# Patch embedding: turns two tiles behind the products, and a first tile of patches in two loads

## What was changed

The first tile's patches come by two loads of 256 tokens each, and each load has a semaphore of its own; the products of the first half of tile 0 wait only for the first. TensorE's loop is written out, and the turns of tile t-2 stand behind the products of tile t. The wait for the row constants moves from behind the products of tile 0 to behind those of tile 1. Behind the last products, the turns of tile 5 now come before the merge; those of tiles 6 and 7 stay where they were.

```diff
-        patch_in = [sem("patches_in0"), sem("patches_in1")]
+        patch_in, patch_half = [sem("patches_in0"), sem("patches_in1")], sem("first_patches_half_in")
...
-            load_patches(0, 0)
+            for n, done in enumerate((patch_half, patch_in[0])):
+                sp.dma_start(patches[:, 0, :, 2 * P * n:2 * P * n + 2 * P], d["patches"][0:1]
+                             .rearrange("o p c n -> (o p) c n")[:, :, 2 * P * n:2 * P * n + 2 * P]).then_inc(done, 16)
...
-            def embed_mm(t, b, i):
-                pe.wait_ge(patch_in[b], 16 * (i + 1))
+            def embed_mm(t, b):
+                pe.wait_ge(patch_half if t == 0 else patch_in[b], 16 * (t // 2 + 1))
                 pe.wait_ge(em_raw.sem, em_raw.recycled(t))
                 for j in range(BPT):
+                    if t == 0 and j == BPT // 2:
+                        pe.wait_ge(patch_in[0], 16)
...
-            embed_mm(0, 0, 0)
-            pe.wait_ge(late_in, 64)
-            with pe.Fori(0, NT // 2 - 1) as i:
-                embed_mm(2 * i + 1, 1, i)
-                embed_tr(2 * i, 0)
-                embed_mm(2 * i + 2, 0, i + 1)
-                embed_tr(2 * i + 1, 1)
-            embed_mm(last, 1, NT // 2 - 1)
+            for t in range(NT):
+                embed_mm(t, t % 2)
+                if t == 1:
+                    pe.wait_ge(late_in, 64)
+                if t >= 2:
+                    embed_tr(t - 2, t % 2)
```

## The computation

```python
xp = input.reshape(B, C, H // P, P, W // P, P)
x = jnp.einsum('bchpwq,dcpq->bhwd', xp, patch_w) + patch_b   # 768 -> 192
x = x.reshape(B, -1, D)
x = _layernorm(x, ln_g, ln_b)
x = x + _sinusoidal_pe(N, D)
identity = x
x = ff(x)                      # the first feed-forward
...
```

## Baseline

| | before |
|---|---|
| median of 3 runs | 1366.3 us (1366.18 to 1366.97) |
| profiled execution: own time | 1370.06 us |
| profiled execution: span | 1368.3 us |
| mean granted TensorE clock | 0.967 |
| busy TensorE, VectorE, ScalarE, GpSimd | 1259.9, 583.2, 581.2, 495.3 us |
| embedding products (line 655) busy | 70.7 us |

### Its profile

The page is one execution under the profiler, slowest core; times in us unless marked ns, Lnnn a source line. Parts: engine busy times, 40 slices in busy tenths (PEclk is TensorE's granted clock), DMA queues, the critical chain, the costliest instruction groups (busy, mean ns, idle before and its releaser), DMA issues.

```text
span 1368.3 us, 21718 instructions
## 1 busy us (share of the span) xinstructions
PE 1259.9 (92%) x7106; PEld 925.3 (68%) x7106; DVE 583.2 (43%) x1475; ACT 581.2 (42%) x1180; POOL 495.3 (36%) x414
## 2 busy tenths in 40 slices
PE   5989997799998999999899999999999999999980
PEld 5977886455654688888787888886555555555550
DVE  3573553455655466577727322222222222222224
ACT  0115553455564455544543322223444444444433
POOL 1343443767562244323024576000333333333330
PEclk9999998899999999999999999999999999999995
DMA  9390000000000200000000544504222222222226
GB/s 314 133 270 18 1 1 0 0 1 1 0 0 1 86 0 0 1 1 1 2 1 12 201 160 156 150 25 168 42 41 41 40 41 42 41 42 42 41 24 187
DMA packets 55759, 79.66 MB, mean 58 GB/s; under 512 B 5472, under 2 KB 49792, under 8 KB 52480
## 3 DMA queue, kind: packets, MB, share of 16 engines
q1 hardware_dynamic: 38528, 56.58, 13.3%
q0 software_dynamic: 14624, 14.36, 7.0%
q10 hardware_dynamic: 2528, 7.62, 1.7%
HBM read 50.03 MB, written 28.51 MB: 57 GB/s over the span
## 4 chain that ended last, share of the span: by engine, by line
PE 67%; issue 5%; DVE 4%; ACT 3%; DMA 1%; POOL 1%; ACTq 0%; SPq 0%; POOLq 0%; DVEq 0%
PE PS L1065 10%; PE PS L1122 10%; PE PS L1144 9%; PE PS L1130 6%; PE PS L1076 6%; PE PS L713 4%; PE PS L793 3%; PE PS L1137 3%; PE PS L725 2%; PE PS L766 2%; PE PS L728 2%; PE PS L834 2%; PE PS L815 2%; PE PS L802 1%; PE PS L776 1%
## 5 line engine op out<-in xcount | busy, mean ns | idle before, releaser
L2203 POOL DMA_INDIRECT acc_rows<-mem x79 | 123.0, 1557 | 360.8 <-DVE mem L1978 188.7
L1969 DVE TENSOR_TENSOR mem<-mem,PS 128x512 f32<-128x512 f32 x79 | 54.3, 688 | 286.3 <-ACT mem L1477 286.3
L1122 PE MATMUL PS<-mem 128*128 x316 | 161.8, 593 | 0.9 <-ACT mem L1467 0.9
L1065 PE MATMUL PS<-rows_split,shared_split 128*128 128x512 f32 x640 | 162.2, 402 | 0.0
L1144 PEld LDWEIGHTS PS<-mem 128*128 128x128 f32 x632 | 100.5, 189 | 60.1 <-issue 60.1
L1065 PEld LDWEIGHTS PS<-rows_split,shared_split 128*128 128x128 f32 x640 | 118.4, 188 | 21.5
L713 PE MATMUL PS<-x_split,ff_split 128*128 128x512 f32 x480 | 129.3, 401 | 2.1 <-issue 2.1
L1607 DVE TENSOR_TENSOR ff_inner<-mem,ff_inner 128x512 fp32r<-128x512 f32 x96 | 78.9, 822 | 109.1 <-ACT ff_inner L1241 108.9
L1144 PE MATMUL PS<-mem 128*128 x632 | 123.8, 339 | 0.8 <-ACT mem L1472 0.8
L1472 ACT COPY mem<-PS 128x512 f32<-128x512 f32 x79 | 46.2, 585 | 169.6 <-PE PS L1137 169.6
L713 PEld LDWEIGHTS PS<-x_split,ff_split 128*128 128x128 f32 x480 | 91.1, 190 | 24.8 <-issue 3.2
(11 more groups left out here) (294 smaller groups left out, 2216.8 us busy)
## 6 DMA issues: line engine op xcount, KB each, us to landing
mem<-in_experts SPq DMA_DIRECT2D x12, 1152.0 KB, 9.9
mem<-in_patches SPq DMA_DIRECT2D x8, 1536.0 KB, 7.4
sorted_rows<-mem SPq DMA_DIRECT2D x1, 7742.0 KB, 33.1
mem<-sorted_rows SPq DMA_DIRECT2D x79, 98.0 KB, 1.9
mem<-in_experts ACTq DMA_DIRECT2D x4, 1152.0 KB, 9.4
acc_rows<-mem SPq DMA_DIRECT2D x8, 384.0 KB, 3.2
mem<-acc_rows SPq DMA_DIRECT2D x8, 384.0 KB, 6.9
out_dram<-mem SPq DMA_DIRECT2D x8, 384.0 KB, 2.6
```

Of the source, the lines that this page charges most:

```text
L1065: mm = pe.matmul(PS[:, 2 + 2 * (m % 2) + g, :], shs[:, w, g, P * m:P * m + P], sx[:, b, x, :], start=i == 0, stop=i == 4)
L1122: pe.matmul(PS[:, 2 * g + b, :], exT[:, b, 0, :], mem[:, bass.ds(w + MI * g, MI)], start=True, stop=False)
L2203: pool.indirect_dma_start(ACC, bass.IndirectOffsetOnAxis(ap=tokidx[:, b:b + 1], axis=0), ey[:, b, :], None, compute_op=ALU.add).then_inc(e ...
```

## A guess before measuring

TensorE was taken to bound the stage through waits at the turns; gains summed to 19 us at most, with VectorE the next limit, leaving 15 us less: 1351.3 us, between 1346.5 and 1358.0.

## Timing with the edit

About level: a run takes 0.36% less time than it did.

| | before | after |
|---|---|---|
| median of 6 runs | 1366.95 us (1366.18 to 1370.94) | 1362.07 us (1360.83 to 1366.30) |
| profiled execution: own time, span | 1370.06, 1368.3 us | 1366.30, 1364.5 us |
| mean granted TensorE clock | 0.967 | 0.966 |

The ratio is 0.9964, with a 95% interval of 0.9947 to 0.9982: faster by 4.9 us, where 15 were predicted. On a second chip it was 0.9984 (0.9971 to 0.9997, 12 runs against 29), 2.6 us by the medians.

What follows compares the result with a forecast made beforehand.

Steps and rivals of the forecast that it cites:

- The later turns take away nearly all of the 12.6 us of waits: TensorE's four waits for GpSimd's tokens at a tile's turns, 12.6 us in all, nearly all go away.
- Both tiles at half clock go back to 8 us: Two tiles' products, 10.10 us each behind waits, return to 7.97 us at full clock: another 4.2 us, nearly all saved.
- The half load starts TensorE 2.4 us earlier: At the start, TensorE begins products about 2.4 us before 8.9 us, estimated from bytes of weights and half tile.
- VectorE's chain from tile 4 on: 11.9, 8.0 and 8 us: VectorE's first step for tile 4 near 54 us; then 11.9, 8.0 and 8 us to tile 7, near 82 us.
- the sum of 19: Gains from turn waits, half-clock tiles and half load: 19 us at most, not all reaching the end.
- The last turns come near 98 us: At the stage's end, the last turns come near 98 us in place of 113.3.
- Patches asked for too soon, as the way to a slower kernel: Gaps of 3.6 us before six tiles, clock at half: about 1382 us; chance of slower by over 0.2%: 0.03.
- What follows moves forward as a whole: Everything behind the last turns keeps its order and comes 15 us sooner, ending at 1351.3 us.

## Afterwards

### Why the direction was right and the size wrong

The kernel became faster by 4.9 us, not by the 15 forecast, mainly because TensorE, freed from its waits at the turns (the transposes of a tile's tokens), ran into the patches of tile 2, which stood behind ScalarE's weight loads. That wait is 5.3 us, and it leaves the clock at a half, so tile 2's products take 10.4 us in place of 8.0. With the first patches in one load, the weights held back until the patches of tiles 2, 3 and 4 were in, and ScalarE's exponential moved ahead of them, the kernel took 1357.2 us, 8.0 us under the same kernel without the last two edits and 10 us under the kernel before on that chip; the exponential alone brought no more than the later turns had (ratio 0.998 to the kernel before, as with the whole first load and the later turns only). So some 5 of the 15 us stay missing even without tile 2's wait: in that kernel's trace the last turns come 2.4 us behind the forecast, with the merge 3 us longer than before (below); the rest is open.

- *The later turns take away nearly all of the 12.6 us of waits.* Right: 4.0 us are left, in one place that the forecast named, where it had some 5 us (tile 6's turns).
- *Both tiles at half clock go back to 8 us.* Half right: the late tile does, but the early one, tile 2, only changes what it waits for. This is the main step that failed. The sum took tile 2's products to follow tile 1's at once. It nowhere set down when its patches were in: about 31.5 us before, while tile 1 ends at 27.6. The wait at the turns, which lasted until 32.6 us, had covered this second one.
- *The half load starts TensorE 2.4 us earlier.* Wrong. It cuts each partition's 12 KB into rows of 1 KB, which came in at 271 GB/s where the whole load ran at 405, so TensorE started at 9.3 us, against 8.9; over the four traces with these half loads it started at 7.8 to 9.3, over those with the whole load at 8.5 to 8.9. The first tile was whole 2.5 us later, ScalarE issued its weight loads from 11.3 to 25.6 us in place of 8.8 to 20.1, and VectorE, which waits for the exponential behind them, began at 27.95 in place of 22.44 us. In the old order this cost 4.1 us (1371.4 us with the half loads alone). In the new order tile 2's wait hides it: with the halves cut into rows of 6 KB VectorE began at 22.4 us again, and the kernel took 1362.8 us, against 1363.5 for the change on that chip. It hides it narrowly: in the kernel with the merge moved ahead, VectorE began at 30.4 us, and it was VectorE that released tile 2, 0.5 us behind its patches.
- *VectorE's chain from tile 4 on: 11.9, 8.0 and 8 us.* Right: 11.9, 7.9 and 8.4. Its start was off: its first step for tile 4 came at 62.0 us in place of 54, and those 8 us are the gap and the slow products of tile 2 (5.3 and 2.5). With the weights held back it came out as forecast, 53.1 us for tile 4 and 81.4 for tile 7 (forecast 82), though TensorE there began at 8.9 us; so the 2.4 us of the half load, counted in the sum of 19, cost the forecast end nothing.
- *The last turns come near 98 us.* They came at 109.3 and, in the second trace, 107.4. Of the 11.3 us missing in the first, 8 are tile 2's. The other 3 are the merge (products of weights of the second attention, ahead of the feed-forward), 9.2 us at a clock of 0.50, where before it ran from 102.7 to 108.9, 6.2 us. The forecast named a lower clock there and put no price on it. Its cause is open: with the merge put ahead of tile 6's turns, and so of the 4 us wait, it still ran at 0.50.
- *Patches asked for too soon, as the way to a slower kernel.* The right mechanism, at one tile instead of six; as a certain cost at tile 2 it belonged in the sum.
- *What follows moves forward as a whole.* In the traces it does, within about 2 us: from the last turns to the end the ten traces have 1252.4 to 1256.6 us. The last turns moved by 4.1 us in the first pair of traces and by 5.2 in the second, the medians by 4.9 and 2.6. The two traces of the kernel before were of executions 3.1 and 4.2 us over their medians, the first of the changed kernel 4.2 over, the second at it; so up to four of the predicted 15 us may be of a slow execution alone, and that was not settled. The executions of the kernel before on the second chip reach from 1361.1 us, at a mean granted clock of 0.973, to 1370.0 at 0.967, and both traces are from the low end (0.967 and 0.968). Over all of them the changed kernel was granted less there, 0.9668 in the mean of 12 against 0.9689 of 29; as an estimate, 0.0021 of 1366 us is 2.9 us, about the price of the merge at half clock, though no trace ties the two together.

### What to carry to other kernels

When a wait is taken away, ask of the engine's next input when it is there, by its landing time in the trace before: a load that nobody waits for may already be later than the new schedule wants it. Loads of another engine's queue that are issued early can hold the DMA engines for nine microseconds, as from 16 to 25 us here, so what is needed first has to be issued first, and the rest held back by a semaphore. Cut a load along the dimension that keeps its rows long: cut into rows of 1 KB, the first half came hardly sooner here than the whole (7.8 to 9.3 us against 8.5 to 8.9).

### What the runs showed of the hardware

- With weight loads of ScalarE pending on their queue (q10), patches issued on SyncE's queue (q1) at 19.9 us moved nothing from 20 to 24 us in the kernels before and after (q10 at 107.3% and 103.7% of the engines). With the exponential first and the patches issued at 18.1 us it was the same until 23 us; then the weights fell off (18.3% from 23 to 24 us) and q1 had 103.1%. With the weights held back q1 had 90.2% from 20 to 24 us.
- From 4 to 8 us rows of 1 KB into each partition loaded at 271 to 341 GB/s in four traces, rows of 6 KB at 392 in one, rows of 12 KB at 401 to 405 in five.
- The merge, short products in three groups, ran at full clock before until about 106.8 us, and then the clock fell to 0.50 although TensorE had been busy without a gap since 102.7. In all seven traces with the later turns the merge ran at 0.50 from its start, 4.0 us of idle time ahead of it in five of them (with a tile's turns in between), 3.75 in one and 1.8 in the one with the merge moved ahead.
